# The out weight's sum of magnitudes made by VectorE in place of ScalarE

## The diff under test

The call of `abs_sum(OUT)` is taken out of ScalarE's list, and VectorE's own `abs_sum`, which was there but not called, is called in VectorE's list between `quant_of_x(0)` and `product(2, 0)`. It is one reduction over 128x2048 f32 with absolute values, and it raises the same semaphore. Nothing else moves.

```diff
@@ scalar @@
             seed_val(0, 0)
             seed_gate(0, 0)
             evacuate_xqT(0)
-            abs_sum(OUT)
             dequant_scales(0)
             centre2(1)
             silu(0, 0)
@@ vector @@
             range_of_x(0)
             invert_x(0)
             quant_of_x(0)
+            abs_sum(OUT)
             product(2, 0)
             product(2, 1)
             add_epsilon(5)
```

## The computation

```python
x = x + xattn(layernorm(x), k, fside, ctx, ctx, 8)    # causal convolutions and two products
x = x + ffn(layernorm(x), gate_w, gate_b, val_w, val_b, out_w, out_b)

def ffn(x, ...):
    gate = silu(bit_linear(x, gate_w, gate_b))
    val = bit_linear(x, val_w, val_b)
    return bit_linear(gate * val, out_w, out_b)

def bit_linear(x, w, b):
    gamma_x = clip(max(abs(x), axis=-1), 1e-5, None)
    x_dq = clip(round(x * 127 / gamma_x), -128, 127) * gamma_x / 127
    gamma_w = clip(mean(abs(w)), 1e-5, None)          # one number for a whole weight
    w_dq = clip(round(w / gamma_w), -1, 1) * gamma_w
    return x_dq @ w_dq.T + b
```

## Where the time went without the edit

| what | value |
|---|---|
| time, median of 3 runs | 176.68 us (176.22 to 177.15) |
| the profiled execution's own time | 176.19 us |
| its span, first to last instruction | 174.5 us |
| TensorE busy | 161.2 us (92%) |
| ScalarE busy | 149.7 us (86%) |
| VectorE busy | 140.3 us (80%) |
| GpSimd busy | 138.1 us (79%) |
| ScalarE's sum of magnitudes (3 weights) | 1902 to 1911 ns each, and 186 to 199 ns to read the accumulator |
| load of the out weight | issued at 8.8 us, landed 13.7 us after its issue |

### One profiled run, no edit

One profiled execution on the slowest core, in us unless ns is written; L12 is line 12 of the kernel. 1 busy time (PEld: TensorE's weight loads), 2 busy tenths in 40 slices (PEclk: granted clock), 3 DMA queues, 4 the chain that ended last, 5 costly groups with the idle time before them and its releaser, 6 DMA issues. The chain is left out here.

```text
span 174.5 us, 3249 instructions
## 1 busy us (share of the span) xinstructions
PE 161.2 (92%) x754; PEld 94.0 (54%) x765; DVE 140.3 (80%) x403; ACT 149.7 (86%) x269; POOL 138.1 (79%) x122
## 2 busy tenths in 40 slices
PE   7999995979999999999999999999999999995672
PEld 7964634444545564655455564647464645681351
DVE  1498964898989888888989888899788789768782
ACT  2359999999999999986989898989899878899960
POOL 1209899999999999999999999999998797401520
PEclk9999999999999999999999999999999999999999
DMA  5899930310109212532062302221022111310001
GB/s 163 275 356 384 381 114 0 87 65 0 32 10 202 68 56 60 171 72 66 0 175 65 90 32 63 62 73 46 20 74 48 46 41 49 90 36 32 0 30 60
DMA packets 20466, 16.13 MB, mean 92 GB/s; under 512 B 13536, under 2 KB 17888, under 8 KB 19936
## 3 DMA queue, kind: packets, MB, share of 16 engines
q1 hardware_dynamic: 20448, 15.93, 30.4%
HBM read 10.68 MB, written 2.10 MB: 73 GB/s over the span
## 5 line engine op out<-in xcount | busy, mean ns | idle before, releaser
L240 POOL TENSOR_TENSOR kv<-vT,ct_all 128x1024 f32<-128x1024 f32 x28 | 60.2, 2166 | 0.4 <-issue 0.4
L268 POOL TENSOR_TENSOR sum<-prod 128x512 f32<-128x512 f32 x30 | 38.2, 1279 | 4.3 <-DVE prod L948 4.1
L1032 DVE TENSOR_TENSOR hid<-v_bank,silu_g 128x512 f32<-128x512 f32 x30 | 20.6, 688 | 7.1 <-ACT silu_g L656 6.9
L656 ACT ACTIVATE silu_g<-g_bank,scales 128x512 f32<-128x512 f32 x30 | 20.5, 683 | 6.6 <-PE v_bank L1586 6.2
L1517 PE MATMUL y_a<-kv,toep 128*128 128x512 f32 x44 | 22.6, 595 | 0.0
L1517 PE MATMUL y_c<-kv,toep 128*128 128x512 f32 x42 | 21.5, 593 | 0.0
L1517 PE MATMUL y_b<-kv,toep 128*128 128x512 f32 x42 | 21.4, 592 | 0.0
L629 ACT ACTIVATE g_bank<-bias_rep,inv_x 128x512 f32<-128x512 f32 x30 | 20.5, 683 | 0.1
L649 ACT ACTIVATE v_bank<-bias_rep,inv_x 128x512 f32<-128x512 f32 x30 | 20.4, 681 | 0.1
L1040 DVE TENSOR_REDUCE hmax<-hid 128x1 f32<-128x1024 f32 x16 | 19.3, 1209 | 0.1
L1586 PE MATMUL v_bank<-w_t,xqT 128*128 128x512 bf16 x60 | 17.9, 379 | 0.0
(11 more groups left out here) (123 smaller groups left out, 339.5 us busy)
## 6 DMA issues: line engine op xcount, KB each, us to landing
x_all<-in_x SPq DMA_DIRECT2D x8, 256.0 KB, 3.2
ct_all<-in_ct SPq DMA_DIRECT2D x8, 256.0 KB, 3.8
toep<-in_toep SPq DMA_DIRECT2D x16, 128.0 KB, 2.3
out<-res SPq DMA_DIRECT2D x16, 128.0 KB, 1.8
w_raw<-in_gw SPq DMA_DIRECT2D x1, 1024.0 KB, 7.5
w_raw<-in_vw SPq DMA_DIRECT2D x1, 1024.0 KB, 10.1
bias_rep<-in_bias SPq DMA_DIRECT2D x1, 1024.0 KB, 11.9
w_raw<-in_ow SPq DMA_DIRECT2D x1, 1024.0 KB, 13.7
```

What stands on the lines that cost most here:

```text
L240: eng.tensor_tensor(o.rearrange("p (i b j) -> p i b j", i=NH, j=NH), vT[:, t % 2, half * P:(half + 1) * P].rearrange("p (b i) -> p i b", i=NH)
L268: eng.tensor_tensor(sum4[:, t % 2, columns_of(half)], src[:, 0:UNIT], src[:, UNIT:], ALU.add).then_inc(sum4_done[half], 1)
L656: act.activation(silu_g[:, columns_of(half)], gate_bank(t, half)[:, :], ACT.Silu, scale=scales[:, t % 2, 0:1]).then_inc(silu_done[half], 1)
L1032: dve.tensor_tensor(hid[:, t % 2, columns_of(half)], val_bank(t, half)[:, :], silu_g[:, columns_of(half)], ALU.mult)\
```

## Expected

The prediction took GpSimd to set the pace where the change acts; VectorE pays nothing and ScalarE gains about 0.3 us, so 0 to 0.3 us come off 176.68 us. It forecast 176.6 us, range 175.9 to 177.2 us.

## On the chip

The kernel needs nearly the same time, 0.4% less.

The kernel after takes 175.82 us (median of 19 executions, 175.36 to 176.82), the kernel before, on the same chip, 176.89 us (19 executions, 176.02 to 177.29). The ratio is 0.996, with a 95% interval of 0.9944 to 0.9976, so the change takes off 0.4 to 1.0 us. In some executions of every kernel TensorE's mean granted clock is under 1.00; in the traces that show it, TensorE has half its clock for 3.4 us from 28 to 29 us or from 163 to 165 us, and with the former an execution takes about 1 us longer, so traces are compared where the clock is alike.

What follows compares the result with a forecast made beforehand.

Steps and rivals of the forecast that it cites:

- VectorE pays nothing: VectorE's idle 2.60 us after tile 0's quantisation factor: the new reduction, at most 2.42 us, ends before the product could start.
- ScalarE gains 0.3 us and not 2.1 us: ScalarE before tile 1's centring: most of the removed pass becomes waiting for VectorE's residual, leaving about 0.3 us.
- The long reduction holds up GpSimd: Strongest way to be slower: GpSimd's folds stand still during VectorE's reduction, 2.4 us later, about 179.0 us; slower class 0.11.
- GpSimd sets the pace, a head start elsewhere has nowhere to go, and the engines come together again: From 20.1 us to near 61.59 us: GpSimd's folds and pairs stay put, so head starts on other engines gain nothing.
- The likeliest class: Whole kernel: time within 0.5% of before, chance 0.76, against 0.13 for faster and 0.11 for slower.
- The sum of 0 to 0.3 us: Whole kernel: the total predicted saving, 0 to 0.3 us off 176.68 us.

## Afterwards

### Why the prediction was nearly right, and what it missed

**The main cause of the measured outcome** (ratio 0.996, 0.9944 to 0.9976; 0.4 to 1.0 us) is that the change gives VectorE one instruction more, so that all its later instructions move by one place in its list. Two of them, the product at 52.7 us and tile 6's range at 79.3 us, had 0.47 and 0.44 us of idle time ahead of them that nothing on another engine accounts for, and both vanish. From the start of GpSimd's `rstd` instruction (one in each tile) near 60 us to that of its last one, 99.69 us passed before and 99.23 after. With ScalarE's pass kept and only a reduction of two columns (0.14 us) added at the new place, it was 99.15 us, and the ratio was 0.9957 (0.9927 to 0.9987). With the change in place and one unused VectorE instruction taken out, so that the list stands where it stood, both idle times came back, the stretch took 99.52 us and the ratio was 1.0013 (0.9981 to 1.0044). The traces carry this and not the ratios: the kernel before with one matmul left out, whose trace runs like before's, had 0.9966 (0.9944 to 0.9987), and at full clock the time of before (176.16 and 176.21 us). Which engine makes the sum is not what counts.

**VectorE pays nothing: right.** The prediction put the reduction at no more than 2.42 us, into 2.60 us of idle time. It took 2.28 us, and the product behind it started at 28.42 us, 28.45 before.

**ScalarE gains 0.3 us and not 2.1 us: right.** Tile 1's centring moved from 30.61 to 30.25 us, 0.36 us; the rest of the pass became a wait of 1.46 us for VectorE's residual.

**The long reduction holds up GpSimd: it didn't.** GpSimd's timeline stands within 0.05 us of before until 59.9 us.

**GpSimd sets the pace, a head start elsewhere has nowhere to go, and the engines come together again: wrong, though by little.** From a timeline without waits until 61 us the prediction concluded that other engines' gains are lost by then. With the head start alone (the change in place, but VectorE's list at its old places) TensorE carried 0.36 us from its transpose at 37.48 us (37.84 before) to 54 us, and GpSimd's next wait, ahead of its fold at 61.59 us, shrank from 0.39 to 0.22 us. With the new places it was gone: the product at 52 us came 0.39 us sooner, and GpSimd's work behind that fold started at 62.49 us, 62.81 before. Work added to TensorE there counts nearly in full: with the change in place and an extra matmul of 0.86 us near 40 us the kernel took 176.54 us at full clock, and 175.72 us with the whole pass back on ScalarE instead. That GpSimd had no wait up to 61 us showed only that nothing held it until then; its first wait behind that was the place to ask who would release it sooner.

**What the prediction didn't see** was an effect of the instruction's mere presence. It priced the moved work (0 to 0.3 us) and took all other instructions to run as before. For the head start alone that sum holds: in the kernel with the change but the old places, GpSimd's last rstd came 0.13 us sooner than before, with the new places 0.43 us sooner. The late product at 52.65 us is what used the head start up, as ScalarE then waited 0.56 us for it and TensorE 0.38 us for ScalarE. So of 0.43 us in the trace some 0.30 us are the two idle times' and 0.13 us are left for ScalarE's slot. These shares hold for that order only: with the new places, the whole pass back in ScalarE's list lost nothing from 60 us on (99.18 us, 99.23 without it).

**The time.** Predicted were 176.6 us and 175.9 to 177.2; the median of 175.82 us lies just under that range, and the measured ratio on the 176.68 us that the prediction started from gives 0.996 x 176.68 = 175.97, just inside. The likeliest class, within 0.5%, holds the ratio, and its interval reaches past 0.5% on the faster side. The sum of 0 to 0.3 us was too small for a gain of 0.4 to 1.0 us, and most of that gain has a cause the sum didn't hold, so that the class was met is in part luck.

**What stays open.** Why VectorE loses about 0.4 us at these two places was not tried. No trace shows the gain with ScalarE's pass in place at full clock throughout; from 60 us on the clock was full and the gain was there (99.18 and 99.15 us, 99.69 before), and the executions at full clock took 175.72 us in both kernels (the kernel before beside them 176.21 and 176.12). With the same unused instruction taken out of the kernel before, the list stands one place earlier: the first idle time was gone, the second had moved on to the next instruction, and the stretch from 60 us took 99.33 us; but the time doesn't show it (ratio 0.9998, 0.9965 to 1.0032), so a move the other way is not shown to pay.

### What to carry to other kernels

An idle time whose named releaser had long ended, or that has none, may belong to the instruction's place in its engine's list; before a small gain is put down to the work that was moved, add a tiny unused instruction at the same spot, or take one out, and see in the trace whether the gain moves with it or the delay only moves on to the next instruction. A stretch in which an engine doesn't wait is no proof that gains on the others are lost: follow them to that engine's first wait behind it. A predicted saving is the part of an emptied slot that isn't refilled by the next wait, here 0.36 of 2.1 us.

### What the runs showed of the hardware that wasn't expected

**Idle times that hang on the place in a list.** In three kernels with VectorE's list at the old place and in the kernel before, the same two instructions had 0.43 to 0.56 us of idle time; in the six with the list moved by one place, at most 0.11 us. Counted with the semaphore records, which the views leave out, the two are VectorE's records 192 and 320 in each of these four traces, so 128 apart. With the list one place earlier a delay stands at the same two counts: the semaphore records there, behind the product and behind the range, start 0.38 and 0.36 us later after their predecessor than in the kernel before. So the delay belongs to the count and not to the instruction.

The page lists packets that load instructions. Its part on DMA queues, of the kernel before; columns are packets, megabytes and their share of the time:

```profile
q14 instruction: 12, 0.10, 0.2%
```

The Trainium skill, page "Runtime: NRT & Kernel Launch", section "Instruction fetch mechanics", says that an engine's instruction memory is refilled in blocks of 16 KiB while it executes, and that crossing a block's border is mostly hidden. By that rule a list's place would cost next to nothing; here VectorE lost about 0.4 us at each of two places. The packets of that queue have 8192 bytes, which over 128 records would be 64 bytes each, and in the four traces one starts 0.67 us after the second of the two instructions; that fits a border of loaded instructions, but no run shows that it is one.

**A long reduction beside GpSimd.** VectorE's reduction of 128x2048 took 2.28 us, 0.14 us less than two of 128x1024 (1.209 us each), while GpSimd folded at its usual 1.27 us.

**TensorE's clock near 29 us.** TensorE had been granted 2.4 GHz and then had 1.2 GHz for about 3 us in some executions and not in others. Windows view of the execution with the whole pass put back (stretch; us; busy us of PE, PEld, DVE, ACT, POOL with counts; granted clock; DMA share; GB/s):

```profile
25.00:28.00 3.00, 1.25 (x5) 0.28 (x4) 2.55 (x4) 3.00 (x5) 3.00 (x4) 1.00 0.00 0
...
29.00:32.00 3.00, 3.00 (x9) 1.48 (x8) 1.34 (x7) 2.42 (x6) 2.88 (x3) 0.50 0.00 0
```

It had been busy 1.25 of the 3 us from 25.5 us on, and 1.24 us of the same 3 us in the profiled execution of the kernel before, which kept its 2.4 GHz. Stretches at half clock lengthen an execution by about as much as the whole effect of this change, so times of a few executions don't settle a question of this size; here the traces did, where the clock was alike.
